# Six slots instead of four for the parts of the projections, and the maxima's two bf16 parts made one after the other

## The edit

`cut_slot` and `res_slot` give each piece one of six slots in place of four. The first four are where they were. The two new ones lie in the context array and in the turned rows `xnT`: up to the piece number `SWITCH` (the first behind the pieces of the first sequence) in the parts that belong to the last sequence, and from there on in those of the first. The loads of the last sequence are put behind the switch, and the queue waits ahead of them for the stores from the two new slots; the loads named late come before them. Before the loop ScalarE waits for the last stores of the two new slots. In the loop, the three steps of `max_parts` come one after the other behind the same reduction, where two of them had followed one reduction later each.

```diff
--- before.py
+++ after.py
@@ -16,6 +16,7 @@
 TC, CC = 1601, 128
 H, D = 16, 16
 NB = 4
+NS = NB + 2
 NU = B * H
 TT = T // P
 NT = B * TT
...
@@ -355,8 +356,8 @@
                 later_loads.append((ctxT[:, c0:c1], a["ctxT"][:, c0:c1], sequence[b]))
             if b == 1:
                 later_loads += [(*load, S["masks_load"]) for load in mask_loads]
-        later_loads += [(*load, S["late"]) for load in late_loads]
-        LOAD_AFTER = [*range(5), *range(6, 6 + 2 * (len(later_loads) - 5), 2)]
+            if b == B - 2:
+                later_loads += [(*load, S["late"]) for load in late_loads]
         FIRST_LOADS, EARLY, LOADED, MASKS, LATE = [16 * len(l) for l in (
             first_loads, early_loads, weight_loads, mask_loads, late_loads)]
 
@@ -386,6 +387,28 @@
             if p[0] == "split":
                 split_of[n] = len(split_of)
         NSPLIT = len(split_of)
+        SWITCH = min(s for n, s in split_of.items() if n >= len(sections[0]) + len(sections[1]))
+        LOAD_AFTER = [*range(5), *range(6, 6 + 2 * (len(later_loads) - 8), 2)]
+        LOAD_AFTER += [max(SWITCH, LOAD_AFTER[-1]) + 6 + 2 * i for i in range(3)]
+
+        def cut_slot(s):
+
+            if s % NS < NB:
+                return cut[:, s % NS, :, :]
+            at = (0 if s >= SWITCH else B - 1) * TC + (s % NS - NB) * (3 * T // 2)
+            return ctxT[:, at:at + 3 * T // 2].bitcast(BF16).rearrange("p (i t) -> p i t", i=3)
+
+        def res_slot(s):
+
+            if s % NS < NB:
+                return res[:, s % NS, :]
+            b = 0 if s >= SWITCH else B - 1
+            return xnT[:, s % NS - NB, b * T:(b + 1) * T]
+
+        def uses(k, before):
+
+            return len(range(k, before, NS))
+
         FIRST = 1 + max(s for n, s in split_of.items() if pieces[n][1] == 0)
         begin = [min(n for n, p in enumerate(pieces) if p[0] != "max" and p[1] == b) for b in range(B)]
         turn_end = {b: 1 + max(n for n, p in enumerate(pieces) if p[:2] == ("turn", b)) for b in range(B)}
@@ -457,22 +480,25 @@
                 s = split_of[n]
                 i = s - (FIRST + NB)
                 if i == 0:
-                    for k in range(NB):
-                        sp.wait_ge(scr[k], 16 * len(range(k, FIRST, NB)))
+                    for k in range(NS):
+                        sp.wait_ge(scr[k], 16 * uses(k, FIRST))
                     sp.wait_ge(S["pool_chain"], 3 * NR)
                     sp.wait_ge(S["setup_done"], 1)
                 if 0 <= i < len(first_stacks):
                     stack_load(*first_stacks[i])
                 sp.wait_ge(S["split_done"], s + 1)
-                sp.dma_start(scratch(b, t, hf, c0, c1), cut[:, s % NB, :, 0:c1 - c0]).then_inc(scr[s % NB], 16)
+                sp.dma_start(scratch(b, t, hf, c0, c1), cut_slot(s)[:, :, 0:c1 - c0]).then_inc(scr[s % NS], 16)
+                if s == LOAD_AFTER[-3]:
+                    for k in range(NB, NS):
+                        sp.wait_ge(scr[k], 16 * uses(k, SWITCH))
                 if s in LOAD_AFTER:
                     dst, src, landed = later_loads[LOAD_AFTER.index(s)]
                     sp.dma_start(dst, src).then_inc(landed, 16)
             rows_load(0, 0)
             sp.wait_ge(S["pool_chain"], 3 * NR + 1)
             stack_loads(NR - 1, NR - 1)
-            for i in range(NB):
-                sp.wait_ge(scr[i], 16 * len(range(i, NSPLIT, NB)))
+            for k in range(NS):
+                sp.wait_ge(scr[k], 16 * uses(k, NSPLIT))
 
             rows_load(1, 1)
             with sp.Fori(0, NU // NR - 1) as i:
@@ -906,9 +932,9 @@
                 _, b, t, hf, c0, c1 = pieces[n]
                 s = split_of[n]
                 act.wait_ge(S["prep_mm"], n + 1)
-                if s >= NB:
-                    act.wait_ge(scr[s % NB], 16 * (s // NB))
-                act.activation(cut[:, s % NB, place_of(t)[0], 0:c1 - c0], ps[:, n % 7, 0:c1 - c0], ACT.Identity,
+                if s >= NS:
+                    act.wait_ge(scr[s % NS], 16 * (s // NS))
+                act.activation(cut_slot(s)[:, place_of(t)[0], 0:c1 - c0], ps[:, n % 7, 0:c1 - c0], ACT.Identity,
                                bias=bqk[:, t, hf:hf + 1]).then_inc(S["hi_done"], 1)
 
             def second_part(n):
@@ -916,7 +942,7 @@
                 _, b, t, hf, c0, c1 = pieces[n]
                 s = split_of[n]
                 act.wait_ge(S["prep_freed"], n + 1)
-                act.activation(cut[:, s % NB, place_of(t)[1], 0:c1 - c0], res[:, s % NB, 0:c1 - c0], ACT.Copy
+                act.activation(cut_slot(s)[:, place_of(t)[1], 0:c1 - c0], res_slot(s)[:, 0:c1 - c0], ACT.Copy
                                ).then_inc(S["mid_done"], 1)
 
             def rows(v, out):
@@ -969,14 +995,16 @@
                                    ACT.Exp, scale=SCALE).then_inc(S["exp_done"], 1)
                     if g == 1 and prev:
                         if isinstance(u, int) and u == 1:
-                            for i in range(NB):
-                                act.wait_ge(scr[i], 16 * len(range(i, NSPLIT, NB)))
+                            for k in range(NB):
+                                act.wait_ge(scr[k], 16 * uses(k, NSPLIT))
                         sums_out(u)
                     if g == 3 and prev:
                         norm_out(u)
                     if g == 5 and nxt:
                         rows(u + 1, bank_of("rows"))
 
+            for k in range(NB, NS):
+                act.wait_ge(scr[k], 16 * uses(k, NSPLIT))
             run_steps(act, step)
             sums_out(NU)
             norm_out(NU)
@@ -1073,8 +1101,8 @@
                 if s:
                     pool.wait_ge(S["split_done"], s)
                 pool.wait_ge(S["mid_done"], s + 1)
-                pool.tensor_tensor(cut[:, s % NB, place_of(t)[2], 0:w], res[:, s % NB, 0:w],
-                                   cut[:, s % NB, place_of(t)[1], 0:w], ALU.subtract).then_inc(S["split_done"], 1)
+                pool.tensor_tensor(cut_slot(s)[:, place_of(t)[2], 0:w], res_slot(s)[:, 0:w],
+                                   cut_slot(s)[:, place_of(t)[1], 0:w], ALU.subtract).then_inc(S["split_done"], 1)
                 if n in BIAS_AT:
                     tile = BIAS_AT.index(n)
                     pool.wait_ge(S["bias_gated"], 1)
@@ -1269,15 +1297,17 @@
                         for i in range(3):
                             max_parts(0, i)
                 elif p[0] == "turn":
+                    if b == B - 1:
+                        dve.wait_ge(S["split_done"], SWITCH)
                     dve.tensor_copy(xnT[:, p[2], b * T:(b + 1) * T], bk).then_inc(S["prep_freed"], 1)
                 elif p[0] == "split":
                     _, _, t, hf, c0, c1 = p
                     s = split_of[n]
                     dve.wait_ge(S["hi_done"], s + 1)
-                    if s >= NB:
-                        dve.wait_ge(S["split_done"], s - NB + 1)
-                    dve.scalar_tensor_tensor(out=res[:, s % NB, 0:c1 - c0], in0=bk[:, 0:c1 - c0],
-                                             scalar=bqk[:, t, hf:hf + 1], in1=cut[:, s % NB, place_of(t)[0], 0:c1 - c0],
+                    if s >= NS:
+                        dve.wait_ge(S["split_done"], s - NS + 1)
+                    dve.scalar_tensor_tensor(out=res_slot(s)[:, 0:c1 - c0], in0=bk[:, 0:c1 - c0],
+                                             scalar=bqk[:, t, hf:hf + 1], in1=cut_slot(s)[:, place_of(t)[0], 0:c1 - c0],
                                              op0=ALU.add, op1=ALU.subtract).then_inc(S["prep_freed"], 1)
                 else:
                     t = p[2]
@@ -1299,8 +1329,9 @@
                 for c in range(NMAX):
                     if (c < HALF and nxt) or (c >= HALF and nxt2):
                         reduce_piece(u, c)
-                    if nxt and HALF - 1 <= c < HALF + 2:
-                        max_parts(u + 1, c - HALF + 1)
+                    if nxt and c == HALF - 1:
+                        for i in range(3):
+                            max_parts(u + 1, i)
                     if prev and c == RSUM_AT:
                         reciprocals(u)
```

More of the change, by code:

```diff
@@ L308, in program @@
         names = ("loaded first_load early late masks_load x_first seq1 seq2 seq3 setup_done ln_done std_ready sqrt_done prep_mm prep_freed hi_done mid_done "
-                 "split_done scr0 scr1 scr2 scr3 stack0 stack1 stack2 stack3 v_ready qk_done exp_done pv_done max_mm max_red "
+                 "split_done scr0 scr1 scr2 scr3 scr4 scr5 stack0 stack1 stack2 stack3 v_ready qk_done exp_done pv_done max_mm max_red "
                  "m_all m_hi m_split rows_tr rows_evac rows_ready masked o_evac norm_mm norm_evac sums_half sums_in rsum_ready y_parts y_done  dve_chain "
@@ L315, in program @@
         S = {n: sem(n) for n in names}
-        scr = [S[f"scr{i}"] for i in range(NB)]
+        scr = [S[f"scr{i}"] for i in range(NS)]
         stack = [S[f"stack{i}"] for i in range(NR)]
```

## The computation

```python
B, T, TC, C, CC, H, D = 4, 512, 1601, 256, 128, 16, 16
xn = layernorm(x)
q, k, v = heads(xn @ Wq + bq), heads(xn @ Wk + bk), heads(xn @ Wv + bv)
y = softmax(causal(q @ k.T * scale)) @ v
qc, kc, vc = heads(xn @ Wcq + bcq), heads(ctx @ Wck + bck), heads(ctx @ Wcv + bcv)
y = y + softmax(qc @ kc.T * scale) @ vc
x = x + tanh(g_xattn) * (merge(y) @ Wp + bp)
xn2 = layernorm(x)
out = shared(xn2)                         # shared(h) = (silu(h @ sg.T) * (h @ su.T)) @ sd.T
for e in range(7):
    out = out + w[..., e] * expert_e(xn2) # w: softmax of the logits, the top two, scaled to sum 1
x = x + tanh(g_ffn) * out
```

## Baseline

| | |
|---|---|
| median of three runs | 1437.19 us (1435.57 to 1438.66) |
| the profiled execution's own time | 1437.22 us |
| its span | 1435.5 us |
| TensorE (PE) busy | 1378.3 us, 96% |
| VectorE (DVE) busy | 868.1 us, 60% |
| ScalarE (ACT) busy | 727.9 us, 51% |
| GpSimd (POOL) busy | 365.7 us, 25% |

### One profiled run, no edit

How to read it: one execution, slowest core, us unless ns; L and a number is a source line. 1 busy time by engine, 2 the same in 40 slices (tenths; PEclk the granted TensorE clock), 3 DMA queues, 4 the chain that set the end, 5 groups by cost and what they waited for, 6 DMA issues and landing times.

```text
span 1435.5 us, 27237 instructions
## 1 busy us (share of the span) xinstructions
PE 1378.3 (96%) x7688; PEld 697.9 (49%) x7689; DVE 868.1 (60%) x1804; ACT 727.9 (51%) x1107; POOL 365.7 (25%) x743
## 2 busy tenths in 40 slices
PE   7889899999999999999999999989999999999997
PEld 4445333333333333333333333354556677777775
DVE  6658688888888888888888888734532222222221
ACT  4534567767666767667676767652100222222221
POOL 5455322222222222222222222210000223323232
PEclk9989999999999999999999999999999999999999
DMA  7654211111111111111111111039003111212211
GB/s 240 206 159 146 85 52 51 49 49 48 48 46 49 50 51 50 49 49 47 47 48 48 50 51 50 18 143 364 0 1 117 40 30 29 37 29 31 34 29 23
DMA packets 57711, 98.43 MB, mean 69 GB/s; under 512 B 7441, under 2 KB 42001, under 8 KB 56657
## 3 DMA queue, kind: packets, MB, share of 16 engines
q1 hardware_dynamic: 50384, 88.10, 18.5%
q0 software_dynamic: 7296, 9.97, 4.3%
HBM read 69.20 MB, written 28.58 MB: 68 GB/s over the span
## 4 chain that ended last, share of the span: by engine, by line
PE 80%; issue 5%; DVE 4%; ACT 1%; DVEq 0%; DMA 0%; POOL 0%; POOLq 0%; SPq 0%; ACTq 0%
PE ps L643 18%; PE ps L808 13%; PE ps L625 10%; PE ps L525 10%; PE ps L821 7%; PE ps L760 5%; PE ps L771 3%; PE ps L692 3%; PE ps L539 2%; PE ps L832 2%; PE ps L628 2%; DVE mx L1214 1%; PE ps L529 1%; PE ps L566 1%; PE ps L599 1%
## 5 line engine op out<-in xcount | busy, mean ns | idle before, releaser
L1214 DVE TENSOR_REDUCE mx<-ps 128x1 f32<-128x512 f32 (+1 forms) x832 | 521.3, 663 | 127.0 <-PE ps L525 96.7
L967 ACT ACTIVATE arena<-ps 128x1024 f32<-128x1024 f32 (+1 forms) x512 | 484.5, 995 | 152.4 <-PE ps L625 148.7
L643 PE MATMUL ps<-arena 128*32 128x512 f32 (+5 forms) x2432 | 290.1, 524 | 0.6 <-ACT arena L967 0.4
L625 PE MATMUL ps<-arena 98*128 98x512 bf16 x832 | 264.2, 380 | 4.5 <-DMA arena<-rowst 4.5
L525 PE MATMUL ps<-arena 96*128 96x512 bf16 x768 | 263.4, 382 | 4.3 <-DVE arena L1279 2.4
L808 PE MATMUL ps<-arena,work 128*128 x608 | 186.4, 460 | 0.6 <-issue 0.6
L1116 POOL TENSOR_SCALAR_AFFINE_SELECT arena<-arena 128x128 f32<-128x128 f32 x256 | 74.8, 292 | 437.4 <-ACT arena L967 427.5
L525 PEld LDWEIGHTS ps<-arena 96*128 96x128 bf16 x768 | 74.3, 97 | 174.0 <-DVE mx L1214 103.2
L1489 DVE TENSOR_TENSOR work<-work,ps 128x352 f32<-128x352 f32 x76 | 39.6, 521 | 179.1 <-ACT work L1033 179.1
L808 PEld LDWEIGHTS ps<-arena,work 128*128 128x128 f32 x608 | 112.6, 190 | 57.4 <-issue 1.1
L1214 DVE TENSOR_REDUCE mneg<-ps 128x2 f32<-128x512 f32 (+2 forms) x192 | 112.4, 640 | 23.0 <-PE ps L535 23.0
(11 more groups left out here) (157 smaller groups left out, 1411.0 us busy)
## 6 DMA issues: line engine op xcount, KB each, us to landing
arena<-in_experts SPq DMA_DIRECT2D x8, 2176.0 KB, 11.8
arena<-k_parts SPq DMA_DIRECT2D x64, 198.1 KB
arena<-k_parts SPq DMA_DIRECT2D x64, 132.1 KB
k_parts<-work SPq DMA_DIRECT2D x24, 300.0 KB, 4.2
q_parts<-work SPq DMA_DIRECT2D x16, 384.0 KB, 3.5
arena<-q_parts SPq DMA_DIRECT2D x64, 96.0 KB
arena<-k_parts SPq DMA_DIRECT2D x64, 66.0 KB
arena<-q_parts SPq DMA_DIRECT2D x64, 64.0 KB
```

Source lines behind the costliest of these rows:

```text
L625: mm = pe.matmul(bk[:, 0:w], kst[r][0:KROWS + MROWS, T + kt * P:T + (kt + 1) * P], qst[r][0:KROWS + MROWS, 1, :], start=True, stop=True)
L643: mm = pe.matmul(ps[32 * q:32 * q + VW, 6, b0:b1], vst[0:kn, r % VR, TT + kt if cross else kt, :], pr[0:kn, c0:c0 + b1 - b0], start=(phase ...
L967: act.activation(pr[:, c0:c0 + n], ps[:, 2 * (g % 2):2 * (g % 2) + 2, :].rearrange("p b n -> p (b n)")[:, 0:n], ACT.Exp, scale=SCALE).then ...
L1214: return dve.tensor_reduce(m, out, AX_X, ALU.max)
```

## Measured

Change in run time: -1.6%.

The changed kernel takes 1414.47 us (median of 4 runs, 1413.27 to 1415.07), the kernel before 1436.42 us in the same comparison (1435.57 to 1438.66): 22.0 us less, a ratio of 0.9844 with a 95% interval of 0.9827 to 0.9861. The profiled execution of the changed kernel has a span of 1411.5 us, that of the kernel before 1435.5 us: 24.0 us less. The profiled execution of the changed kernel is the fastest of its four, so the traces differ by 2 us more than the medians.

What follows compares the result with a forecast made beforehand. It took TensorE as the bound: waiting for PSUM banks at a reduced clock in the projections, nearly full in the loop. 1437.2 - 13 - 7 = 1417 us, range 1405 to 1430 us.

Steps and rivals of the forecast that it cites:

- Most of the 37.4 us that ScalarE waits for stores will go: Projections: with six slots most of ScalarE's 37.4 us idle for stores goes; TensorE, waiting for PSUM banks, wins less.
- TensorE's idle time falls by 9 us: Projections: TensorE idles 12.9 us in two 40 us stretches, of which 9 us were taken as won.
- A denser stream wins back 4 us of clock: Projections: TensorE's 67 us of work would be 59 us at full clock; a denser stream was to win 4 us.
- The last sequence's loads still come in time: Projections: loads come some ten pieces ahead of use; otherwise they land late and give 1443 us (slower: chance 0.03).
- The two bf16 parts fit into an idle 0.81 us of VectorE: Loop: parts fit ahead of the next reduction at no cost; turned maxima save 0.1 to 0.15 us a head, 7 us.
- Sum: 13 us in the projections and 7 us in the loop: Whole kernel: 1437.2 us less 13 us in the projections and 7 us in some 62 heads gives 1417 us.
- The two parts add: Whole kernel: the 13 us from the projections and the 7 us from the loop were both subtracted in full.

## Afterwards

### Why the time fell as predicted, and which terms were off

The forecast was 1417 us with a range of 1405 to 1430; the time is 1414.5 us. The main cause is that ScalarE waits far less for the stores that read its slots. With the back-to-back steps of the maxima in both kernels, going from four slots to six cut ScalarE's waits for stores from 32 to 13 us, and the projections from 147.1 us to 134.5 us. The kernel that only lacks the two slots was 8.8 us under the kernel before, the whole change 22.0 us. The smaller cause is in the loop over the heads: with the maxima's steps alone changed, the kernel was 9.9 us faster. In its loop the 62 heads from the first turned maxima (the small TensorE product behind those steps) to the last took 760.5 us, as in the changed kernel, against 770.0 us in the kernel before and in the kernel with the slots alone.

- *Most of the 37.4 us that ScalarE waits for stores will go, and TensorE gets part of it by way of the PSUM banks.* Right. The waits for all stores fell from 42.1 to 13.2 us, and a kernel with six slots for the stored parts but four for the f32 rest kept the whole gain (21.2 us). So it was the store, not the piece's way over VectorE and GpSimd, that held a slot.
- *TensorE's idle time falls by 9 us.* Too much. From 3 us to the first score product of the loop it fell by 5.7 us, from 24.9 to 19.2 us.
- *A denser stream wins back 4 us of clock.* Too little, and this was the larger term: the same 394 matmuls took 115.3 in place of 125.8 us, 10.5 us less, at a granted clock of 0.99 in place of 0.93. The forecast had found 8 us of slow clock in 80 us of the projections and took half of them without a reason; the clock there rose from 0.88 and 0.87 to 1.00. By an estimate from those rows the 8 us were too few as well: a clock of 0.88 and 0.87 over 40 us each is some 20 us at half the clock, which costs 10 us. Four matmuls that take 1.03 us took 2.07 us behind a gap of 2.98 us, so that gap cost its own length and slow matmuls behind it. The two errors, 3.3 us too much and 6.5 us too little, pull against each other, and that is luck: 13 us were forecast for the projections, 16.2 us are between the two traces. Kernels traced on one other chip say less: with four slots 145.3 and 147.1 us, with six 133.7 and 134.9 us, so 11.9 us between the means, 5.4 us of it busy time and 6.5 us idle time. How much of these 5.4 us is clock stays open. The four-slot stretch varies by some 5 us between traces, which is more than the error of the forecast.
- *The last sequence's loads still come in time.* Right: the changed kernel has no wait for them, and the moved loads with four slots (1424.7 us) can't be told apart from the old order (1423.6 us).
- *The two bf16 parts fit into an idle 0.81 us of VectorE ahead of the next reduction, and the turned maxima lose 0.1 to 0.15 us a head, 7 us.* Right in kind and a little too small: the 62 heads took 9.5 us less, 0.15 us each. Its account of the wait was incomplete. The profile named the second part as what TensorE waited for; the reduction of product 9, which frees the bank, ended 0.07 us ahead of it and was more in the way. With both parts put behind the reduction of product 8, the second part was done 0.6 us before that reduction ended, yet the idle time grew to 0.38 us a head and the kernel took 1435.1 us, no less than the kernel before beside it (1433.5 us). With only the second part left behind the reduction of product 9, it took 1415.8 us, and 6.5 of the heads' 9.5 us stayed.
- *Sum: 13 us in the projections and 7 us in the loop.* The sum had no term for the seam: the way from the first score product, with which the loop begins, to the first turned maxima grew from 8.9 to 10.5 us as the granted clock of the 10 us behind the first score fell from 0.75 to 0.57. So 16.2 us ahead of the first score, 1.6 us given back and 9.5 us in the heads make up, to 0.1 us, the 24.0 us between the two traces.
- *The two parts add.* Right: the slots alone gave 11.9 us, the maxima's steps alone 9.9 us, both together 22.0 us.

The Trainium skill (Perfetto Trace Analysis, section "DMA Instruction — HWDGE (DVE, Sync)") says that the semaphore of a DMA is raised only once its last write is confirmed, and that this can be long with HBM as the target. That bears on why a slot is held so long: the stores of 300 KB took 4.2 us from issue to landing in the kernel before (median of 24; 5.2 us in the changed kernel), against 1.04 us for GpSimd's step, the longest of a piece. How much of the 4.2 us is the confirmation, no run here shows.

### What to carry to other kernels

Where TensorE's granted clock is under 1.00, size a wait at its idle time and at the slow matmuls behind it: read the busy time of the stretch beside what the same matmuls take at the full clock. Count a buffer's slots over its whole use, the landing of the store included, and give more of them to the array that the store reads, not to those that only the engines use. Put short steps where their engine idles anyway, ahead of its next wait, and not in front of the reduction that frees a bank.

### What the runs showed that was not expected

- The two bf16 steps, of 0.16 and 0.18 us, moved from ahead of the reduction of product 8 to behind it, cost 21.3 us in all: TensorE's stretch from the first score to the first product with `Wp` grew from 794.5 to 815.8 us. The reduction of product 9 came about 0.35 us later (0.76 us behind its product, against some 0.41 us in the changed kernel, estimated from a row that holds two reductions), and each of the 62 heads took 0.35 us longer. In the loop the delay of that one reduction went into the time in full.
- The reduction of product 8 itself starts earlier: 0.41 to 0.43 us behind its product where a bf16 part stands ahead of it, 0.50 or 0.51 us where none does, in nine or ten heads of each of seven traces. These 0.09 us are most of the 0.12 us by which the reduction of product 9 comes earlier with the change. Why it starts sooner stays open; VectorE had idled 0.23 to 0.52 us ahead of it in the one case and 0.72 or 0.81 us in the other.
- The two new slots for the f32 rest were not needed; without them the kernel was 21.2 us faster than the kernel before, with them 22.0 us, on another chip; the intervals overlap.
- The clock still falls at the seam of the stages in the changed kernel: it is 0.79 and 0.70 in two 10 us stretches, around and behind the 4.56 us in which TensorE waits for the first row maxima. In the 10 us behind the first score it is 0.50 to 0.62 in all five traced kernels with six slots and 0.68 to 0.76 in all three with four. What makes this difference stays open. The 10 us stretches from 130 to 150 us:

```profile
130.00:140.00 10.00, 3.55 (x11) 1.13 (x10) 3.33 (x6) 3.06 (x5) 5.37 (x7) 0.79 0.49 154
140.00:150.00 10.00, 9.88 (x49) 3.60 (x48) 6.71 (x14) 5.84 (x8) 1.58 (x5) 0.70 0.09 34
```

That wait is what is left of the seam between the stages, and no run here tried to shorten it.
